# Folding the mask sums of tiles 4 to 15 once more before the row counts of a graph attention kernel

## What was changed

For tiles 4 to 15 VectorE adds the two halves of the 1024 mask sums once more, in place, to 512 columns in bf16, and waits for its own first addition before that. The semaphore `halves` therefore counts two steps for each of these tiles, and the new function `folds_done` gives the value to wait for. TensorE takes four one-column matmuls for the count of such a tile. Tiles 0 to 3 are left as they are.

```diff
--- before.py
+++ after.py
@@ -250,6 +250,10 @@
 
             return 16 * (len(range(t % TS, NR, 4)) * (t % TS < 4) + len(range(FIRST, t + 1)[(t - FIRST) % TS::TS]))
 
+        def folds_done(t):
+
+            return FIRST + 2 * max(0, t - FIRST + 1)
+
         def wait_mask(eng, t):
             if t < BY_ACT:
                 eng.wait_ge(sem.masks_made, NR + t - FIRST + 1)
@@ -289,7 +293,7 @@
                     wait_mask(sp, t - TS)
                 if t >= RING:
                     sp.wait_ge(sem.products, max(FIRST, t - RING + 1))
-                    sp.wait_ge(sem.halves, max(FIRST, t - RING + 1))
+                    sp.wait_ge(sem.halves, folds_done(t - RING))
                 sp.dma_start(a[:, t % RING, :], adj_blocks[t - FIRST]).then_inc(a_block[t % TS], 16)
 
             def store(t):
@@ -310,7 +314,7 @@
             store(7)
             store(8)
             sp.wait_ge(sem.products, LAST_LATE)
-            sp.wait_ge(sem.halves, LAST_LATE)
+            sp.wait_ge(sem.halves, folds_done(LAST_LATE - 1))
             sp.dma_start(bias_rows[:, 0, :], bq.rearrange("(a n) -> a n", a=1).broadcast_to([P, H])).then_inc(sem.biases_in, 16)
             sp.dma_start(bias_rows[:, 1, :], bk.rearrange("(a n) -> a n", a=1).broadcast_to([P, H])).then_inc(sem.biases_in, 16)
             for t in range(9, LAST - 1):
@@ -381,7 +385,7 @@
             for i in range(STAGES):
                 gp.wait_ge(raw_saved[i], 16 * len(range(i, LAST, STAGES)))
             gp.wait_ge(sem.products, LAST_LATE)
-            gp.wait_ge(sem.halves, LAST_LATE)
+            gp.wait_ge(sem.halves, folds_done(LAST_LATE - 1))
             gather_before_last()
 
             gp.wait_ge(sem.out_done, 16 * LAST)
@@ -674,6 +678,8 @@
                 dve.wait_ge(sem.counts, max(FIRST, t - 1))
                 src = mask_of(t).bitcast(f32)
                 v.tensor_tensor(cs[:, t % 2, :], src[:, 0:N // 2], src[:, N // 2:N], ALU.add).then_inc(sem.halves, 1)
+                dve.wait_ge(sem.halves, folds_done(t) - 1)
+                v.tensor_tensor(cs[:, t % 2, 0:N // 4], cs[:, t % 2, 0:N // 4], cs[:, t % 2, N // 4:N // 2], ALU.add).then_inc(sem.halves, 1)
 
             def base_rows(n):
 
@@ -849,7 +855,7 @@
 
             def match_slots():
                 dve.wait_ge(sem.products, LAST_LATE)
-                dve.wait_ge(sem.halves, LAST_LATE)
+                dve.wait_ge(sem.halves, folds_done(LAST_LATE - 1))
                 dve.wait_ge(one.slot_sub, 2)
                 dve.wait_ge(one.slot_key, 3)
                 dve.wait_ge(one.id_rows, 1)
@@ -1224,11 +1230,12 @@
                 n = set_of(t)
                 if n >= 2:
                     pe.wait_ge(sem.counts_kept, n - 1)
-                pe.wait_ge(sem.halves, max(FIRST, t + 1))
-                for j in range(PIECES):
+                pe.wait_ge(sem.halves, folds_done(t))
+                pieces = PIECES if t < FIRST else PIECES // 2
+                for j in range(pieces):
                     fold = cs_first[:, j, t, :] if t < FIRST else cs[:, t % 2, j * P:(j + 1) * P]
                     last = mm(count_bank(n)[:, t:t + 1], fold, ones_b[:, 0:1],
-                              start=(j == 0), stop=(j == PIECES - 1))
+                              start=(j == 0), stop=(j == pieces - 1))
                 last.then_inc(sem.counts, 1)
 
             def prefix(n):
```

## The computation

```python
q = (inst_feature[sub] @ Wq.T + bq).reshape(-1, HEADS, DK)
k = (inst_feature[obj] @ Wk.T + bk).reshape(-1, HEADS, DK)
att = ((q * k).sum(-1) / np.sqrt(DK)).T
scores = jnp.zeros((HEADS, n, n))
scores = scores.at[:, sub, obj].set(att)
mask = (1.0 - aggregator_matrix).astype(bool)
scores = jnp.where(mask[None], -jnp.inf, scores)
scores = scores.at[:, di, di].set(1e-07)
attn = jax.nn.softmax(scores, axis=2)
return (attn.sum(axis=0) / HEADS) @ inst_feature
...
x = _layernorm(x + _L0_gnn_ref(x, adj, ...), axis=-1)
```

## The kernel as it stood

| | before |
|---|---|
| median of 3 runs | 158.05 us (157.82 to 159.96) |
| profiled execution's own time | 158.62 us |
| span in the profile | 156.5 us |
| TensorE matmul busy | 143.9 us (92%) |
| VectorE busy | 107.2 us (69%) |
| ScalarE busy | 89.4 us (57%) |
| GpSimd busy | 91.2 us (58%) |
| mean granted TensorE clock | 0.982 |
| chain that ended last | GpSimd 54%, issue 17%, TensorE 14%, VectorE 8%, DMA 5% |

### Profiler output for the unedited kernel

How to read it: one execution, slowest core, us unless ns; L and a number is a source line. 1 busy time by engine, 2 the same in 40 slices (tenths; PEclk the granted TensorE clock), 3 DMA queues, 4 the chain that set the end, 5 groups by cost and what they waited for, 6 DMA issues and landing times.

```text
span 156.5 us, 2365 instructions
## 1 busy us (share of the span) xinstructions
PE 143.9 (92%) x796; PEld 108.4 (69%) x796; DVE 107.2 (69%) x278; ACT 89.4 (57%) x119; POOL 91.2 (58%) x95
## 2 busy tenths in 40 slices
PE   7599999959999999999999999999989999998930
PEld 2388888837787777878777788777766874585610
DVE  0686975744299892982987762765666993779892
ACT  3543222024897648998789513999847338555200
POOL 4677888787787877787777777777710400002010
PEclk9999999996999999999999999999999999999997
DMA  4999999794699993144550694760134941622113
GB/s 131 399 361 377 380 396 390 277 349 189 239 411 394 301 374 105 65 159 185 198 201 2 191 344 174 209 231 5 68 135 147 136 187 71 257 78 80 61 67 138
DMA packets 14526, 33.09 MB, mean 212 GB/s; under 512 B 3888, under 2 KB 4016, under 8 KB 12976
## 3 DMA queue, kind: packets, MB, share of 16 engines
q1 hardware_dynamic: 7136, 23.68, 42.2%
q10 hardware_dynamic: 4528, 8.15, 14.2%
q0 software_dynamic: 2848, 1.10, 3.2%
HBM read 24.51 MB, written 8.40 MB: 210 GB/s over the span
## 4 chain that ended last, share of the span: by engine, by line
POOL 54%; issue 17%; PE 14%; DVE 8%; DMA 5%; ACT 0%; DVEq 0%
POOL adjv L356 54%; PE main L1208 4%; PE main L1209 3%; DMA adjv<-adj,idx 3%; PE e L1273 2%; PE e L1282 2%; DMA ed_in<-edges 2%; DVE mx L792 1%; PE e L1301 1%; PE e L1287 1%; DVE late L943 0%; DVE xs L955 0%; DVE xs L938 0%; DVE xsub L928 0%; DVE fstats L945 0%
## 5 line engine op out<-in xcount | busy, mean ns | idle before, releaser
L356 POOL DMA_INDIRECT adjv<-adj,idx x79 | 85.6, 1083 | 25.9 <-issue 23.8
L1208 PE MATMUL main<-xh,m 128*128 128x512 f32 x192 | 79.2, 412 | 0.0
L1209 PE MATMUL main<-xl,m 128*128 128x512 f32 x192 | 75.1, 391 | 0.0
L1208 PEld LDWEIGHTS main<-xh,m 128*128 128x128 f32 x192 | 36.0, 188 | 7.4 <-issue 0.7
L1209 PEld LDWEIGHTS main<-xl,m 128*128 128x128 f32 x192 | 36.1, 188 | 7.2 <-issue 0.7
L429 ACT ACTIVATE xh<-xs 128x512 fp32r<-128x512 f32 (+1 forms) x11 | 9.1, 827 | 20.1 <-DMA xs<-x 20.1
L1311 PE MATMUL main<-xh,m 128*128 128x512 f32 x64 | 17.0, 402 | 3.6 <-ACT xh L429 1.8
L466 ACT ACTIVATE a<-a,minus 128x2048 f32<-128x2048 f32 x9 | 18.0, 1998 | 0.9 <-ACT stage L444 0.9
L468 ACT ACTIVATE m<-a,ones_f 128x2048 fp32r<-128x2048 f32 x9 | 18.1, 2008 | 0.3
L440 ACT ACTIVATE stage<-main 128x512 f32<-128x512 f32 x15 | 8.8, 592 | 16.6 <-PE main L1209 8.3
L1315 PE MATMUL main<-xl,m 128*128 128x512 f32 x64 | 17.4, 410 | 0.0
(11 more groups left out here) (168 smaller groups left out, 123.5 us busy)
## 6 DMA issues: line engine op xcount, KB each, us to landing
a<-adj_blocks SPq DMA_DIRECT2D x12, 1024.0 KB, 7.6
out<-xs SPq DMA_DIRECT2D x16, 256.0 KB, 2.4
prod_rows<-stage ACTq DMA_DIRECT2D x15, 257.0 KB, 3.5
xs<-x ACTq DMA_DIRECT2D x5, 512.0 KB, 10.2
a<-adj_first SPq DMA_DIRECT2D x5, 512.0 KB, 7.7
xs<-x ACTq DMA_DIRECT2D x6, 256.0 KB, 5.5
a<-adj_first SPq DMA_DIRECT2D x6, 256.0 KB, 5.4
adjv<-adj,idx POOLq DMA_INDIRECT x79, 3.3
```

The costliest lines, as they stand in the source:

```text
L356: g.indirect_dma_start(adjv[:, c:c + 1], None, flat, bass.IndirectOffsetOnAxis(idx[:, c:c + 1].bitcast(u32), 0)).then_inc(adj_lot[lot], 16)
L1208: mm(main[:, t % 4, :], mask, xh[:, k, :], start=(k == 0), stop=False)
L1209: last = mm(main[:, t % 4, :], mask, xl[:, k, :], start=False, stop=(k == T - 1))
```

## A guess before measuring

It took GpSimd's 79 gathers to set the end. From 158.05 us it took off 0.2 for TensorE's saved matmuls and added 0.8 for delayed gathers: 158.7 us, range 157.1 to 160.8.

## Timing with the edit

Run time went up by 2.3%.

The kernel after takes 161.5 us (median of 4 runs, 160.81 to 162.54) against 157.94 us (157.49 to 159.96); the ratio is 1.023, 95% interval 1.018 to 1.028. It is slower by about 3.5 us. Beside a later set of experiments the same kernel took 162.0 us (1.028, interval 1.018 to 1.038). The kernel before spreads much more from one execution to the next than the one after: in that set its times ran from 156.7 to 161.7 us, those of the kernel after from 161.7 to 162.4. The ratios leave out executions that ran over 1.5% above the fastest of the same kernel, for the kernel before 9 of 13 in the first set of experiments and 3 of 7 in the second, so a ratio isn't that of the medians.

A forecast was written before the change was run, and what follows sets the result against it.

The forecast's parts named there:

- What bounds the kernel: From the wait for the last lot of edges on, GpSimd's 79 gathers set the end, not TensorE's products.
- The gain on TensorE: Four count matmuls fewer save 0.10 us per tile; only tiles 14 and 15, behind the wait, count: 0.2 us gained.
- VectorE's added time: Twelve folds of about 0.4 to 0.45 us; the two ahead of the last scan fit idle time, not reaching the end.
- The mechanism on GpSimd: A gather that starts inside a two-operand VectorE operation seems to wait for that operation's end.
- Its size: Gather delay: 0.08 us per fold, 0.7 us for eight to ten; shifted mask sums may add or take about a microsecond.
- TensorE's longer wait: Ahead of the last lot of edges, TensorE's 1.08 us wait only grows by 1.0 us, with no cost counted.
- without a pause: Up to the middle of tile 13, TensorE was said to run products with no idle time.

## Looking back

### Why the prediction was wrong

It said 158.7 us (157.1 to 160.8), same within 2%; measured are 161.5 us, 3.5 us more than before.

The main cause of the outcome is that the last lot of gathered edges comes later, because VectorE's mask sums now run over the starts of more gathers. The last gather ended 2.5 us later than before (116.40 against 113.89), the last scan started 1.5 us later, and in a second profile of the same kernel TensorE's prefix sum behind it came 2.1 us later. The second cost is 1.2 us behind the last VectorE operation; the third, in one of two profiles, 1.5 us of TensorE at 1.2 GHz. Against them stand 0.2 us gained on TensorE and about 1 us at the landing of the last gather: from its end to the last scan it took 3.09 us before, while two stores moved beside it (165 GB/s), and 2.12 after, with nothing moving.

By the medians the gathers' share is about half. With mask sums and folds replaced by reductions of one operand, so that no gather waits for them, the kernel with the fold took 157.05 us and the one without it 155.46: 1.6 us of the 3.5 remain without any delay of gathers by them. In the two profiles that is 1.0 us in the tail and 1.0 us at the landing of the last gather (3.98 us for 2.95, both with stores beside it), less 0.2 and 0.1 us. The low clock is not needed for the loss: at a mean clock of 0.987 or more the kernel before ran 156.7 to 158.7 us (8 executions); the one execution of the kernel after at 0.990 took 160.8, and one with its wait filled, at 0.992, 161.1.

- What bounds the kernel (right). It said that GpSimd's gathers set the end and not TensorE's products. With the mask sums replaced by reductions of the same 1.22 us that read one operand, the gathers of the kernel before took 2.9 us less (82.7 us for 85.6) and its span was 3.1 us shorter.
- The gain on TensorE (right). 0.10 us per tile, of which only tiles 14 and 15 count, 0.2 us: from the last prefix sum to the transposes it took 10.11 us with eight matmuls and 9.90 with four, wherever the clock was full. The rest only lengthened TensorE's wait.
- VectorE's added time (right). The fold was put at 0.4 to 0.45 us and took 0.425; the two ahead of the last scan left 2.49 us idle.
- The mechanism on GpSimd (right). It said that a gather which starts inside a two-operand VectorE operation waits for its end. In all ten profiles a gather that started 0.06 to 1.0 us into a mask sum, with two operands in SBUF, ended about 0.82 us after the sum, unless a further VectorE operation held it longer. An operation with one of its two operands in PSUM held none (0.94 us for the gather of 77.90 after), so "two-operand" was too wide; and a mask operation with a single operand did hold gathers (1.44 us for 0.94), in the kernel before as well as after. With one-operand reductions in place of sums and folds the gathers took 82.6 us, with twelve folds' worth of VectorE time still in place. The Trainium skill, "SBUF — State Buffer", section "Who interferes with whom", says that a VectorE instruction with two SBUF inputs contends with a GpSimd instruction that reads SBUF, and that one with a single input outside the two-port modes does not; the trace agrees, with 1.62 us for 0.94 in one gather behind a mask sum and 0.94 us for those inside reductions.
- Its size (the step that failed first). It took 0.7 us for hits of the folds themselves and let the shift of the mask sums average out. It was the other way round: none of the five delayed gathers behind 79 us waited for a fold, no gather started inside one, and with the fold alone replaced by a one-operand reduction the kernel took 162.1 us, no less than with it. The price on the gathers was the shift of the sums. The term was put at 0.8 us with a microsecond either way, and measured +2.5 us at the end of the last gather and +1.5 and +2.1 us at the prefix sum. The profile before was a favourable case: a random phase would cost a mask sum 1.22 x 1.22 / 2.5 = 0.6 us, an estimate from its duration and the 1.25 us period, and the sum of tile 11 cost 0.1 us there. With four count matmuls and no fold at all the gathers took 88.4 us in the one profile, since the mask sum of tile 11 no longer waited for TensorE's counts and started 0.20 us ahead of a gather instead of 0.23 us behind it; that kernel's median, 159.95 us, is not above the 159.85 of the kernel before beside it.
- TensorE's longer wait (left out). It said that the wait "only grows", as if idle time were free. In the profile it was 3.01 us and not 1.08, and behind it the granted clock was 0.50 from 121 to 124 us: from prefix sum to transposes 11.39 us and not 9.90. The loss behind such a wait is shown, but not that the change brings it. With twelve idle memsets on VectorE and nothing else changed, the prefix sum came as in the kernel before (117.51), and yet the wait was 2.72 us and the part behind it 12.81 us for 10.11: TensorE reached the wait earlier, and it had not run at 1.2 GHz for some 3 us at 35 to 39 us as it had in the profile of the kernel before. There it did so behind a pause of 2.22 us for the high part of x, so the prediction's "without a pause" up to tile 13 was a misreading as well. The Trainium skill, "TensorE: Matmul & The Clock Gate", Part 1, knows two states, 1.2 and 2.4 GHz, by recent activity; the granted clocks of 0.50 and 1.00 agree. In the second profile of the kernel after the low clock fell on work that nothing waited for and cost nothing, and filling the wait with idle matmuls kept the clock at 1.00 in a profile without lowering the median (162.2 us beside 162.0). So its share in the median is open, between nothing and 1.5 us.
- The tail (left out). From the end of the last normalisation to the end of the span it takes 2.74 to 2.78 us in the three profiled kernels with VectorE's old number of instructions and 3.8 to 4.0 in the seven profiles with twelve more, even where those are empty memsets ahead of the last scan (3.92). The 0.2 us of work that the memsets add ran in idle time, so this is some 1.2 us for twelve instructions and their waits, whatever they do. The Trainium skill, "Runtime: NRT & Kernel Launch", section "Instruction fetch mechanics", says that an engine's code comes in blocks over a queue of its own and that a taken branch out of the blocks held costs a fetch. This kernel ends with a branch over its general case, but no run here shows which fetch it is, and why twelve instructions add it stays open.

What stays open besides: how the parts share in each execution. In 20 later executions the kernel before itself ran from 156.7 to 161.8 us, with the mean clock at 0.987 or more in those up to 158.7 us and at 0.984 or less in all above 159 us (its profiled execution, 158.6 us at 0.982, lies between). Twelve of the 20 were above 159 us and their median is 159.5, so against a typical one of them the 162.0 us of the kernel after is 2.5 us more. The kernel with the memsets took 161.5 us, only 0.5 us less than the kernel after beside it, although its last gather ended at 114.76 in the profile: the medians alone don't tell the gathers' delay from tail and clock, and it is the profiles and the one-operand kernels that show it. Of the kernel before there is one profile.

### What to carry to other kernels

Before VectorE work is added beside a critical row of GpSimd gathers, list the VectorE operations that hold a gather (here those with two SBUF operands, and the one-operand masks) and ask where each falls against the gathers' starts. Twelve sums with one operand fewer were worth 3.1 us of span here, while 48 matmuls fewer were worth 0.2. A profile in which the starts happen to miss each other is one draw, and anything that moves either side by some tenths of a microsecond, even a saving on a third engine, draws again. Idle time on TensorE ahead of the last stretch can be a cost of its own: 1.5 to 2.7 us in the profiles in which the clock fell behind it.

### What the runs showed of the hardware

- A gather's moment of contention lies early: the one that started 0.23 us ahead of a mask sum took 0.94 us, and the one that started 0.20 us behind a sum's start took 1.84. Over all profiles, starts up to 0.01 us behind that of a mask sum were not held by it and starts 0.06 to 1.0 us behind it were. A fold that starts 0.04 us behind the sum did not hold the waiting gather further.
- A reduction over 1024 f32 columns takes VectorE 1.216 us, as long as a two-operand sum with 1024 results (1.224), and holds no gather: those that started inside one took 0.94 to 0.95 us, but for one that ran into the mask operation of the next point.
- A single operand is no guarantee. In the kernel after a gather that started 0.12 us ahead of a one-operand mask operation took 1.44 us and ended 0.12 us after it; the same pair stands in the kernel before (49.10 and 49.23). Gather and mask operation:

```profile
48.73 1.44 POOL L360 DMA_INDIRECT adjv<-adj,idx  x1 [0.30 <-issue]
48.85 1.20 DVE L673 TENSOR_SCALAR m<-a 128x2048 fp32r<-128x2048 f32 x1
```

- A gather's values landed 2.12 to 2.29 us after its end with the DMA queues idle, and 2.95 to 3.98 us with two stores of 256 KB moving beside it.
- Twelve more VectorE instructions with their waits, even memsets of 59 ns, went with a last stretch of 3.8 to 4.0 us for 2.75, in all seven profiles that have them.
